# Expert mixture: the first three routing steps taken one pair sooner in the second and third block

### What is the reference?

```python
def _moe_forward(x, router_w, router_bias, up_proj, gate_proj, down_proj, sh_gate, sh_up, sh_down):
    ...
    logits = flat @ router_w.T
    topk_scores, topk_idx = jax.lax.top_k(logits + router_bias, TOPK)      # 2 of 16
    topk_scores = jax.nn.softmax(topk_scores, axis=-1)
    combine = combine.at[jnp.arange(N)[:, None], topk_idx].add(topk_scores)
    up_all = jnp.einsum('nd,kde->nke', flat, up_proj)
    gate_all = jnp.einsum('nd,kde->nke', flat, gate_proj)
    hidden = jax.nn.silu(gate_all) * up_all
    down_all = jnp.einsum('nke,ked->nkd', hidden, down_proj)
    out = jnp.einsum('nk,nkd->nd', combine, down_all)
    sh_hidden = jax.nn.silu(flat @ sh_gate.T) * (flat @ sh_up.T)
    return out + sh_hidden @ sh_down.T
...
x = _layernorm(x + _L0_ffn_ref(...))
x = _layernorm(x + _L1_attn_ref(...))        # the delta rule
```

### What does the change do?

In the blocks with b > 0 the routing generator of each engine is advanced at p = 1, 2, 3, 5 and 6 instead of 2, 3, 4, 5 and 6. The logits with the pick, the Exp, and the one-hot rows are therefore issued one step sooner; the transposes (p = 5) and `c_CT` (p = 6) stay where they were. The first block (b = 0) keeps its order. The fourth has no block to route, so that its order stays too.

```diff
--- before.py
+++ after.py
@@ -1248,7 +1248,7 @@
             if b and p:
                 for _ in range(1 if p < 5 else 3):
                     next(rest, None)
-            if 1 < p < 7:
+            if p in ((1, 2, 3, 5, 6) if b else (2, 3, 4, 5, 6)):
                 next(route, None)
             if b > 1 and p == 1:
                 turned()
```

### What did one profiled run look like?

One profiled execution on the slowest core, in us unless ns is written; L12 is line 12 of the kernel. 1 busy time (PEld: TensorE's weight loads), 2 busy tenths in 40 slices (PEclk: granted clock), 3 DMA queues, 4 the chain that ended last, 5 costly groups with the idle time before them and its releaser, 6 DMA issues.

```text
span 1789.5 us, 41198 instructions
## 1 busy us (share of the span) xinstructions
PE 1546.2 (86%) x17764; PEld 805.1 (45%) x17764; DVE 1205.5 (67%) x2337; ACT 907.3 (51%) x1258; POOL 665.9 (37%) x705
## 2 busy tenths in 40 slices
PE   5888877799999999999987988789989889898985
PEld 1222222233334333433422544567777778665542
DVE  5878775777875776567454667666666675565766
ACT  1676664467675776577574233344544444333220
POOL 1110110256654655466474004367655576100000
PEclk9999998899999999999999999999999999969998
DMA  4000002222232322223120100000000001100000
GB/s 147 1 1 1 1 1 80 69 69 85 81 98 58 91 69 69 69 85 86 52 69 14 62 1 1 14 15 3 15 15 15 15 3 47 49 2 1 2 12 12
DMA packets 32407, 70.61 MB, mean 39 GB/s; under 512 B 5329, under 2 KB 7057, under 8 KB 31969
## 3 DMA queue, kind: packets, MB, share of 16 engines
q1 hardware_dynamic: 32224, 67.98, 13.1%
HBM read 47.45 MB, written 20.51 MB: 38 GB/s over the span
## 4 chain that ended last, share of the span: by engine, by line
PE 58%; DVE 27%; ACT 7%; issue 5%; POOL 3%; DMA 1%; SPq 0%; DVEq 0%; ACTq 0%; POOLq 0%
PE ps L159 56%; DVE a_MX L371 4%; DVE b_mx L802 3%; PE ps L221 1%; POOL d_XI L1627 1%; POOL d_tmp L1624 1%; DVE d_KV L1519 1%; DVE b_VL L749 1%; POOL b_EL L874 1%; DVE st L165 1%; ACT d_L L162 1%; ACT d_XE L162 1%; DVE sq L200 1%; DVE st L191 1%; DVE X L197 1%
## 5 line engine op out<-in xcount | busy, mean ns | idle before, releaser
L874 POOL TENSOR_TENSOR b_EL<-b_X,b_EH 128x1024 f16<-128x1024 f32 x160 | 341.1, 2133 | 310.8 <-ACT b_EH L162 310.7
L802 DVE TENSOR_REDUCE b_mx<-ps 128x2 f32<-128x666 f32 x256 | 217.1, 848 | 100.0 <-PE ps L159 99.8
L1624 POOL TENSOR_TENSOR d_tmp<-d_G,d_XI 128x31 f32<-128x31 f32 (+15 forms) x248 | 129.2, 521 | 279.7 <-DVE d_G L1555 260.9
L856 ACT ACTIVATE b_X<-ps 128x1024 f32<-128x1024 f32 x160 | 163.8, 1024 | 134.4 <-PE ps L159 133.5
L162 ACT ACTIVATE b_EH<-b_X 128x1024 f16<-128x1024 f32 x160 | 169.1, 1057 | 27.9 <-PE ps L159 16.7
L371 DVE TENSOR_REDUCE a_MX<-ps 128x2 f16<-128x1024 f32 x128 | 155.5, 1227 | 39.4 <-PE ps L159 39.2
L408 ACT ACTIVATE a_E<-ps 128x1024 f32<-128x1024 f32 x128 | 131.2, 1025 | 96.9 <-PE ps L159 96.5
L159 PE MATMUL ps<-b_M,b_S 128*128 128x512 f16 (+1 forms) x768 | 177.6, 385 | 2.0 <-ACT b_X L856 2.0
L1627 POOL TENSOR_TENSOR d_XI<-d_XI,d_tmp 128x31 f32<-128x31 f32 (+15 forms) x248 | 140.1, 565 | 19.4
L159 PE MATMUL ps<-b_Hk,b_Hq 64*128 64x333 f16 x512 | 82.7, 320 | 39.8 <-DVE b_mx L802 36.5
L390 POOL TENSOR_TENSOR a_QS<-a_QS,a_MR 128x512 f16<-128x512 f16 x16 | 18.5, 1155 | 255.4 <-ACT a_MR L162 255.4
(11 more groups left out here) (305 smaller groups left out, 3323.8 us busy)
## 6 DMA issues: line engine op xcount, KB each, us to landing
b_S<-s_xk SPq DMA_DIRECT2D x48, 336.0 KB, 6.4
b_M<-s_xq SPq DMA_DIRECT2D x48, 256.0 KB, 5.0
s_xk<-b_Hk SPq DMA_DIRECT2D x16, 336.0 KB, 2.2
s_xk<-b_Lk SPq DMA_DIRECT2D x16, 336.0 KB, 2.5
s_xq<-b_Hq SPq DMA_DIRECT2D x16, 256.0 KB, 2.0
s_xq<-b_Lq SPq DMA_DIRECT2D x16, 256.0 KB, 2.0
d_XI<-eye SPq DMA_DIRECT2D x8, 512.0 KB, 3.6
f_w<-f_w SPq DMA_DIRECT2D x1, 2048.0 KB, 8.2
```

The costliest lines, as they stand in the source:

```text
L802: v.e.tensor_reduce(out, PS[:, bk:bk + 2, 0:333], AX, ALU.max).then_inc(sem("b_mx"), 1)
L856: a.e.activation(b_X[k % 2], PS[:, bk:bk + 2, :], ACT.Exp, scale=0.125).then_inc(sem("b_ex"), 1)
L874: last = p.e.tensor_tensor(b_EL[k % 6], b_X[k % 2], b_EH[k % 6], ALU.subtract)
L1624: e.tensor_tensor(tm, a, x, ALU.mult).then_inc(*p.step())
```

### How fast was the old version?

| | |
|---|---|
| median of 3 runs | 1786.88 us (1786.11 to 1788.91) |
| the profiled execution's own time | 1791.45 us |
| its span | 1789.5 us |
| PE busy | 1546.2 us (86%) |
| DVE busy | 1205.5 us (67%) |
| ACT busy | 907.3 us (51%) |
| POOL busy | 665.9 us (37%) |
| mean granted TensorE clock | 0.953 |

### Faster or slower?

Run time stayed within half a per cent, down by 0.4%.

The changed kernel took 1786.6 us (median of 20 runs, 1782.15 to 1791.05). The kernel before, run 20 times beside it, had a median of 1793.17 us; the median of its first three runs (1786.88 us) had been at the fast end of its scatter (1784.83 to 1804.02 us). The ratio of the runs is 0.996, with a 95% interval of 0.9947 to 0.9973: 0.4% faster, or 7.2 us with an interval of 4.8 to 9.5 us.

The account below looks back on a forecast made before the run. VectorE was taken to pace the later pairs of each block; 1.06 + 2.55 = 3.6 us, carried to the end, gave 1783.3 us. With a possible clock gain in block two, the likeliest was 1783.0 us, range 1780.0 to 1787.3.

Parts of the forecast that it names:

- The second block: Pair 4: without the one-hot chain the product starts at its up-projection's end, 1024.57 us, winning 1.06 us.
- The third block: Pair 3 wins 0.93 us as the table loads move to pair 2, freed pair 4 wins 1.62: 2.55 us.
- The clock in the second block: After TensorE's 2.20 us wait, a shorter gap returns up to 1.8 us from two half-clock pairs; possible, not likely.
- the strongest way to the other side: Longer TensorE gap brings a half-clock stretch in the delta-rule stage, eating the gain and 4 us more: 1791 us; slower 0.08.
- The total: All after the mixture hangs on its chain, so the summed 3.6 us should carry to the end: 1783.3 us.

Follow-up runs that it names:

- run 20: Not a run's label but a count: the unchanged kernel before, run 20 times beside the changed kernel, median 1793.17 us.

### Why was the prediction right in its mechanism and its direction, and too small in its total?

The prediction was a gain of 3.6 us from the mixture's chain, a little more if a half-clock stretch vanished, 1783.0 us from a start of 1786.88 us. The changed kernel took 1786.6 us and was 0.4%, or 7.2 us, faster than before. Half of that gain is explained.

**Main cause.** The part of the gain that is shown is 3.67 us. A 1.62 us chain of small VectorE instructions, which makes the one-hot routing rows, stood in the expert pair in which VectorE also normalizes the previous block and in which TensorE waited for it. One pair sooner it runs while VectorE waits for a projection or a Silu. In the third block the Exp with its table load also stood ahead of a Silu for which VectorE waited. Between the ends of the routing of the first and of the third block the kernel before took 78.11 us (78.07 in a second trace) and the changed one 74.44 us (74.42). With the one-hot rows alone put back, 1.60 us of the 3.67 were left, all in the third block: some 2.1 us belong to the one-hot rows and 1.6 to the steps ahead of them, the Exp and the pick.

**The second block: forecast 1.06 us, measured 0.94.** VectorE's first product of the fourth expert pair was to start when its up projection ended; it started 0.11 us behind it. With the one-hot rows back in pair 4 nothing was left of the gain (33.03 us for the block against 33.04 before).

**The third block: forecast 2.55 us, measured 2.73.** The forecast was 0.93 us at pair 3 and 1.62 us at pair 4. Counted from the end of the second block's routing, the product of pair 3 came 1.11 us sooner (27.55 us against 28.66) and that of pair 4 2.73 us (31.79 against 34.52), so pair 4 gave 1.62. The earlier pick and Exp, with the one-hot rows back, won 1.59 us: they open room at pair 3, which the one-hot chain then uses up while it frees pair 4. One detail of the forecast was wrong: both the Exp's table load and the Silu's behind it were to leave pair 3. The Silu's load stayed (1.28 us at 1053.78), since a Sigmoid of the delta rule loads its own table before it. With the one-hot rows back in pair 4 VectorE still idled 1.03 us there. It cost nothing in the changed kernel, because there the one-hot chain ends later, at 1056.21 against 1055.67 us for the Silu. TensorE's 3.48 us wait for the one-hot rows, forecast to shrink, went altogether, and its wait for the end of the routing grew from 4.49 to 7.11 us. The Exp's table load took 1.28 us in each trace. The Trainium skill (ScalarE: Activation LUTs, What ACT_TABLE_LOAD costs) gives about 1283 ns for the load, and the trace agrees; the drain of about 1380 ns that it adds does not show here, where the load starts 0.02 us behind the Silu before it and the Exp 0.01 us behind the load's end.

**The clock in the second block: a shorter gap was held possible, and did not come.** TensorE's wait for the routing's end stayed at 2.20 us, since its own work had moved forward with VectorE's, and two of the projections behind it ran slow again (1.72 and 1.81 us, against 1.02 and 1.12 at full clock).

**Slower through more half-clock stretches, the strongest way to the other side: it did not happen.** The mean granted clock of the changed kernel was 0.953 over 20 runs and 0.955 over 12 more, against 0.949 over 35 runs of before.

**The total: this is the step that was mis-sized.** All that follows was to carry the gain over unchanged, 3.6 us, or 3.9 with the clock. Measured were 7.2 us (4.8 to 9.5) and, in a repetition, 7.7 us (ratio 0.9957, 0.9939 to 0.9975). In both the least gain of the interval lies above 3.67 us. Some 3.5 us are therefore not accounted for by the chain. Of them the higher mean clock may carry about 2.5, an estimate: within one kernel's runs an execution with a mean clock lower by 0.01 took about 5 us more (2 to 8 from kernel to kernel), and the difference is 0.005. But why the clock should be higher isn't shown. Three explanations were tried. That the time reacts doubly to the chain is ruled out: with 8 us more of VectorE work in the two pairs the chain grew by 7.3 us and the time by 4.8 us (1.6 to 8.1). That the unchanged delta rule runs differently behind a shorter mixture isn't borne out by the traces: the time behind the stretch was 712.3, 715.8 and 713.7 us in three traces of the old order and 714.4, 711.0 and 710.5 us in three of the new one, a mean of 2.0 us less, among differences of 3.5 us within one kernel (and 712.2 and 713.5 us in two kernels with a part of the new order). That the new places win something which the chain's length hides stays open: padded back to the old length of the chain the changed order was still 3.8 us under before (0.4 to 7.3), while the kernel before run against itself came out 0.0021 above itself, with an interval of 1.0000 to 1.0042. The other kernels narrow this down a little: each edited one came out faster than its own chain accounts for (to some 3 us each), by 3.5, 4.0 and 4.1 us with the whole new order, by 1.6 and 0.9 with a part of it, and by 2.4 with the old order and 8 us more. One place is seen in the traces. Behind a TensorE wait of 3.94 us in the last mixture, 32 equal matmuls took 6.75 and 6.74 us in the two traces of before and 5.15 to 5.38 us in all six edited kernels, 1.4 to 1.6 us less, the one with the old order among them. Whether this holds in their other executions, and why, is not shown. The rest of the excess remains unexplained.

**The start.** The forecast of 1783.0 us began from three runs with a median of 1786.88 us, and later medians of the same kernel were 1793.5 and 1795.2 us. That the forecast time and the measured one lie 3.6 us apart is the sum of two errors of opposite sign, a start that was some 6 us too low and a gain that was too small. That the measured time lies in the forecast range, whose upper end was 1787.3 us, is luck: the chain's 3.67 us taken from 1793.17 us would have been 1789.5 us.

### What carries over to other kernels?

Put small dependent chains (routing, masks, tables) where the engine that runs them is idle waiting for another, and not in the step in which it paces; here such a chain, moved ahead by one pair with the steps that feed it, won 3.7 us with no work removed. Before counting a table load as gone from a place, look at which function stands before it there. Price such a move by two rows, the start of the next instruction that paces and the end of what it truly needs, and check it on the distance between two fixed instructions inside the stage, which repeated to 0.04 us where the whole time scattered by more than 10 us. For a gain below half a per cent, don't start the sum from a median of three.

### What did the runs show of the hardware?

A part of this kernel's scatter on one core lies in the half-clock stretches. A delta-rule step that begins after a TensorE wait of about 1.5 us was followed by 7 us at a granted clock of 1.00 in one execution and of 0.50, then 0.82, in another of the same program, 4.5 us of difference. The Trainium skill (TensorE: Matmul & The Clock Gate, Part 1: The HAM clock gate) says of a kernel's start that the clock's ramp is run-variable. These two traces show the same in the middle of a kernel. A half-clock stretch can also change its place: with the wait for the one-hot rows lengthened to 4.96 us, the slow projections stood behind that wait, and those behind the next, shorter wait (1.40 us) ran at full clock. Of the 8.1 us put in, the slow ones added 0.8 us up to the routing's end, and the fast ones gave back 1.6 us behind it.
